# Gated norms of a transformer tower: separate waits for the gate's tables, and a reordered choice of experts

## What was changed

The gate's two tables are put first among the loads and get a semaphore `gate_loaded`; the first gate product waits for that one alone, and the other loads are waited for by SyncE and, where marks are counted, by TensorE ahead of the first count. In `choose` (L3) the marks are placed ahead of the softmax sum and its reciprocal. In `weigh` (L2) the softmax is not divided by its sum first: the chosen shares are summed, 1e-9 times the whole sum is added, and one division follows. The fillers around the second count go from 20 and 14 to 8 and 26.

```diff
+        loads = gate.loads + [x for x in loads if x not in gate.loads]
+        first, rest = len(gate.loads), len(loads) - len(gate.loads)
+        gate_loaded, loaded = ph.counts(16 * first), ph.counts(16 * rest)
...
             def _(sp):
-                for buf, name in loads:
+                for buf, name in loads[:first]:
+                    sp.dma_start(buf[:], tower.dram[name]).then_inc(gate_loaded.sem, 16)
+                for buf, name in loads[first:]:
                     sp.dma_start(buf[:], tower.dram[name]).then_inc(loaded.sem, 16)
-                sp.wait_ge(loaded.sem, loaded.at(16 * len(loads)))
+                sp.wait_ge(gate_loaded.sem, gate_loaded.at(16 * first))
+                if rest:
+                    sp.wait_ge(loaded.sem, loaded.at(16 * rest))
...
                 def judge(c):
                     if c == 0:
-                        pe.wait_ge(loaded.sem, loaded.at(16 * len(loads)))
+                        pe.wait_ge(gate_loaded.sem, gate_loaded.at(16 * first))
...
                 def count(k):
+                    if k == 0:
+                        pe.wait_ge(loaded.sem, loaded.at(16 * rest))
                     pe.wait_ge(chosen.sem, chosen.at(k + 1))
...
                 if counting is not None:
                     count(0)
-                    keep_busy(20)
+                    keep_busy(8)
                     count(1)
-                    keep_busy(14)
+                    keep_busy(26)
                     turn(0)
                     turn(1)
...
-                def invert_total(k, floor):
+                def invert_total(k):
                     step(dve.tensor_reduce(each(total, k), flat(share, k), AX, ALU.add))
-                    if floor:
-                        step(dve.tensor_scalar(each(total, k), each(total, k), floor, None, ALU.add))
                     step(dve.reciprocal(each(total, k), each(total, k)))

                 def weigh(k):
                     dve.wait_ge(exped.sem, exped.at(k + 1))
-                    invert_total(k, None)
-                    step(dve.tensor_tensor(flat(share, k), flat(share, k), to_experts(total, k), ALU.mult))
+                    step(dve.tensor_reduce(each(total, k), flat(share, k), AX, ALU.add))
                     step(dve.tensor_tensor(part(share, k), part(share, k), part(mark, k), ALU.mult))
-                    invert_total(k, 1e-9)
+                    step(dve.tensor_reduce(each(place, k), flat(share, k), AX, ALU.add))
+                    step(dve.scalar_tensor_tensor(each(total, k), each(total, k), 1e-9, each(place, k), ALU.mult,
+                                                  ALU.add))
+                    step(dve.reciprocal(each(total, k), each(total, k)))
...
                 def choose(k):
-                    dve.wait_ge(exped.sem, exped.at(k + 1))
-                    invert_total(k, None)
                     if k == 1:
                         step(dve.memset(mark[0:CHUNKS * CHUNK - COLS, CHUNKS - 1, :, :], 0.0))
                     place_marks(k).then_inc(chosen.sem, 1)
+                    dve.wait_ge(exped.sem, exped.at(k + 1))
+                    invert_total(k)
```

More of the change, by code:

```diff
@@ L259, in gated_norm_phase @@
         squared, var_made, logged, rooted, scaled = [ph.counts(TILES) for _ in range(5)]
-        loaded, cleared, judged, marked = ph.counts(16 * len(loads)), ph.counts(1), ph.counts(2), ph.counts(2)
+        loads = gate.loads + [x for x in loads if x not in gate.loads]
+        first, rest = len(gate.loads), len(loads) - len(gate.loads)
+        gate_loaded, loaded = ph.counts(16 * first), ph.counts(16 * rest)
+        cleared, judged, marked = ph.counts(1), ph.counts(2), ph.counts(2)
         exped = ph.counts(2 if needs_exp else 0)
```

## The program it belongs to

```python
# L2_ffn: NE, TOPK = 8, 2
flat = _rmsnorm(x, ln2_w).reshape(-1, Cx)
probs = jax.nn.softmax(flat @ router_w.T, axis=-1)
tp, ti = jax.lax.top_k(probs, TOPK)
tp = tp / (jnp.sum(tp, axis=-1, keepdims=True) + 1e-09)
weights = jnp.sum(tp[..., None] * jax.nn.one_hot(ti, NE, dtype=flat.dtype), axis=1)
...
# L3_ffn: E = 8
probs = jax.nn.softmax(x @ gate_w + gate_b, axis=-1)
idx = jnp.argmax(probs, axis=-1)
prb = jnp.take_along_axis(probs, idx[:, None], axis=1)[:, 0]
one_hot = jax.nn.one_hot(idx, E, dtype=jnp.float32)
pos = (jnp.cumsum(one_hot, axis=0) * one_hot).sum(-1).astype(jnp.int32) - 1
kept = pos < C
```

## Baseline

| what | value |
|---|---|
| time, median of 3 runs | 3343.57 us (3341.24 to 3367.22) |
| the profiled execution, its own time | 3340.73 us |
| its span in the trace | 3338.9 us |
| TensorE busy | 3045.4 us, 91% |
| VectorE busy | 2144.7 us, 64% |
| ScalarE busy | 1768.1 us, 53% |
| the phase's first memset in its three runs | at 539.0, 1884.4 and 3000.4 us |

### One profiled run, no edit

How to read it: one execution, slowest core, us unless ns; L and a number is a source line. 1 busy time by engine, 2 the same in 40 slices (tenths; PEclk the granted TensorE clock), 3 DMA queues, 4 the chain that set the end, 5 groups by cost and what they waited for, 6 DMA issues and landing times. The chain is left out here.

```text
span 3338.9 us, 60593 instructions
## 1 busy us (share of the span) xinstructions
PE 3045.4 (91%) x22307; PEld 1885.5 (56%) x22307; DVE 2144.7 (64%) x4177; ACT 1768.1 (53%) x3895; POOL 1174.2 (35%) x1167
## 2 busy tenths in 40 slices
PE   7999989999999999989888889996799999989999
PEld 6999857446465554357455533334466566655444
DVE  7999745016364553358568544445899999965777
ACT  1323245665756566556525433334566666655666
POOL 4666511001010011027257322223677777750000
PEclk9999989999999999999999999997899999999999
DMA  2000000000000000000000032210100000003776
GB/s 88 15 20 11 1 19 12 1 7 2 7 4 4 4 5 6 2 7 2 9 1 1 25 65 56 56 33 16 25 12 5 4 5 5 4 16 37 72 67 65
DMA packets 75645, 66.40 MB, mean 20 GB/s; under 512 B 20502, under 2 KB 70840, under 8 KB 74936
## 3 DMA queue, kind: packets, MB, share of 16 engines
q1 hardware_dynamic: 75352, 62.52, 11.0%
HBM read 55.58 MB, written 2.51 MB: 17 GB/s over the span
## 5 line engine op out<-in xcount | busy, mean ns | idle before, releaser
L707 ACT ACTIVATE p_hidden<-p_hid_ps,net_bias 128x344 f32<-128x344 f32 x816 | 382.7, 549 | 230.5 <-PE p_hid_ps L654 171.4
L680 PE MATMUL p_y_ps<-p_hidden,net_down 128*64 128x344 f32 x1632 | 287.8, 466 | 2.1 <-DVE p_hidden L756 1.9
L654 PE MATMUL p_hid_ps<-xn,net_up 64*128 64x344 f32 x1248 | 242.3, 490 | 8.1 <-PEq L316 4.6
L2785 DVE TENSOR_TENSOR p_hid<-p_silu,p_pair_ps 128x344 f32<-128x344 f32 x288 | 134.7, 509 | 172.9 <-PE p_pair_ps L2734 95.1
L756 DVE TENSOR_TENSOR p_hidden<-p_hidden,p_row 128x344 f32<-128x344 f32 x384 | 175.3, 513 | 78.3 <-ACT p_hidden L707 45.1
L2766 ACT ACTIVATE p_silu<-p_pair_ps 128x344 f32<-128x344 f32 x288 | 116.0, 454 | 201.3 <-PE p_pair_ps L2723 201.3
L1919 POOL TENSOR_TENSOR p_rot<-p_rot,p_cross 128x512 f32<-128x512 f32 x128 | 160.4, 1275 | 126.5 <-DVE p_cross L2074 126.5
L2470 POOL TENSOR_TENSOR p_qt<-p_qt,p_q_sum 97x512 f32<-97x512 f32 (+1 forms) x44 | 46.4, 1054 | 445.3 <-DVE p_q_sum L2413 445.3
L680 PEld LDWEIGHTS p_y_ps<-p_hidden,net_down 128*64 128x64 f32 x1632 | 103.7, 136 | 160.3 <-issue 49.5
L1932 POOL TENSOR_TENSOR p_prob<-p_prob,p_total 128x1024 f32<-128x1024 f32 (+1 forms) x128 | 185.5, 1470 | 12.4 <-DVE p_total L2100 12.4
L2712 POOL TENSOR_TENSOR p_weighted<-routed_hn,p_row 128x344 f32<-128x344 f32 x96 | 88.9, 946 | 262.0 <-PE p_pair_ps L2739 206.5
(11 more groups left out here) (475 smaller groups left out, 7978.2 us busy)
## 6 DMA issues: line engine op xcount, KB each, us to landing
p_row<-gated_rows SPq DMA_DIRECT2D x192, 86.0 KB, 2.9
p_row<-mark_rows SPq DMA_DIRECT2D x192, 86.0 KB, 10.6
tok_x<-in_tok_x SPq DMA_DIRECT2D x11, 384.0 KB, 3.1
out<-h SPq DMA_DIRECT2D x12, 172.0 KB, 3.4
shared_value_pairs<-shared_values SPq DMA_DIRECT2D x16, 128.0 KB, 2.5
p_swapped<-xn SPq DMA_DIRECT2D x64, 32.0 KB, 1.9
p_x<-in_tok_x SPq DMA_DIRECT2D x5, 384.0 KB, 3.1
p_kinds<-in_tok_c3w SPq DMA_DIRECT2D x1, 1280.0 KB
```

Source lines behind the costliest of these rows:

```text
L654: mm = pe.matmul(hid_ps[k % ring][:, 0:TILE], w_up[half(g), n, :], x[half(g), cols(t)], start=True, stop=not experts or by_rows)
L680: mm = pe.matmul(y_ps[u][half(g), 0:TILE], w_down[:, n, :], hid[k % hidden_ring][:], start=n == 0, stop=last and not experts)
L707: act.activation(hid[k % hidden_ring][:], hid_ps[k % ring][:, 0:TILE], func, bias=b_up[:, n:n + 1]).then_inc(act_done.sem, 1)
L2785: dve.tensor_tensor(hid[n % ring_h][g][:], silu[n % 2][g][:], c_of(n, g)[:, 0:TILE], ALU.mult).then_inc(hid_ready.sem, 1)
```

## Timing with the edit

The edit hardly moved the run time (-0.49%).

| | before | after |
|---|---|---|
| time, median of 20 runs each | 3342.06 us (3333.25 to 3370.57) | 3326.27 us (3321.28 to 3357.58) |
| the profiled execution, its own time | 3340.73 us | 3321.35 us |
| its span | 3338.9 us | 3319.5 us |

The ratio after to before is 0.9951, 95% interval 0.9932 to 0.9969: 16.4 us less (0.0049 x 3342), with 10.4 to 22.7 as its bounds.

What follows compares the result with a forecast made beforehand. The changed phase was taken as some 140 us of 3341, so only a fraction of a per cent was in reach. Terms 11.4 + 0.5 + 1.5 = 13.4 us, all on the path, gave 3330 us, range 3323 to 3340.

Steps and rivals of the forecast that it cites:

- forecast 11.4 us shorter: Second run of the phase: 4.4 us for the load wait, 5.2 for the clock, 1.8 for VectorE's shorter chain.
- 4.4 for the wait: Second run: TensorE's 4.39 us stand before the first gate product, until the experts' weights land, should nearly vanish.
- 5.2 for the clock: Second run, tiles after the wait: without the pause the clock should hold, saving an estimated 4 x 1.3 us.
- 1.8 for the weights without the first division: Second run, VectorE's chain: loses a reciprocal (0.42 us), a product (0.51) and about 0.7 us; 1.8 with gaps.
- the 1.4 us of a fast tile: Second run: a tile takes about 2.7 us at the low clock, against 1.4 later, which ScalarE sets.
- forecast 2.0 us shorter: Third run: 0.5 us from the wait for loads plus 1.5 from the earlier second count and moved fillers.
- 0.46 us of idle time: Third run: the wait for loads is only 0.46 us, entered in the sum as 0.5.
- the forecast's 2: Third run: eight fillers ahead and marks not waiting for sum and reciprocal bring the second count some 2 us forward.
- as feared: Third run: 26 fillers instead of 14 ahead of the transposes may outlast VectorE, which had kept the transposes waiting 2.13 us.
- 1.5 had been counted: Third run: gain counted for the second count some 2 us earlier, as the fillers may outlast VectorE.
- the 12 further fillers: Third run: moved behind the count; in the case for the other side they outlast VectorE by more than the count gained.
- the some 140 of the forecast: The phase's three runs, said to take together some 140 us of 3341.

## Afterwards

### Why the prediction was right, and where its terms were off

The main cause of the measured gain: in the second run of the phase TensorE no longer stops for weights that it doesn't need yet. With only the separate semaphore for the gate's tables put into the kernel before, this run took 39.20 us instead of 48.44, 9.24 of the 14.95 us that the three runs of the phase lost in the full change. Part of that is the wait (the first gate product starts 4.55 us sooner), and the rest is clock: with the wait kept, but filled with 18 useless products, the run took 43.98 us, 4.46 less. The gate's tables were issued first in this run before the change too; it was the shared semaphore that made them wait for the experts' weights.

Point by point:

- The second run of the phase was forecast 11.4 us shorter, as 4.4 for the wait, 5.2 for the clock and 1.8 for the weights without the first division. It measured 10.93: 4.55, 4.69 and 1.69. The clock's term was estimated as four tiles at 1.3 us each and was 0.5 us too large. The term for the weights hangs on the clock too: another kernel differs from the changed one only in the fillers of the third run, but in its trace the fillers ahead of the second run's first transposes took 4.88 us at a granted 0.68 instead of 3.40 at 1.00. VectorE was done as early, TensorE wasn't, and the second run took 38.48 us, only 0.72 less than with the first division.
- The forecast put the 1.4 us of a fast tile down to ScalarE. In the kernel before TensorE was shown busy in all of the 9.90 us of fast tiles and ScalarE in 8.20, so that isn't shown; the term needs only the measured 1.4.
- That the clock would hold once the pause was gone was an assumption of the forecast. It held: the granted clock in the 9.2 us behind the first gate product went from 0.50 (1.2 GHz) to 1.00 (2.4 GHz), in the full change, with the separate semaphore alone and with the filled wait alike.
- The third run was forecast 2.0 us shorter, and it was 4.06. This is the step that failed in size. The gate's wait gave 0.74 us (with the separate semaphore alone the run went from 45.62 to 44.88) where its 0.46 us of idle time had been taken. The second count came 2.3 us earlier than with the separate semaphore alone, close to the forecast's 2. The fillers behind it did outlast VectorE, as feared, but by 0.3 us only, so that the transposes started 1.9 us earlier where 1.5 had been counted.
- What the sum left out was the clock of the transposes. Before, a pause of 2.13 us stood ahead of them, and they took 5.52 us at a granted 0.69; with 26 fillers there is no pause, and they took 4.06 at 1.00, 1.5 us less. With 14 fillers behind the count, and all else as in the change, the pause came back, the transposes took 5.62 us and the run 42.80 us. The forecast counted the 12 further fillers only as a delay; in this pair of kernels they also went with the higher clock. That they keep it is likely, but not shown: 26 fillers were traced once, and behind the pause the transposes took 5.52 to 5.62 us in four traces, but 4.12 in a fifth, with 20 fillers ahead of the count and 14 behind it.
- Placing the marks ahead of the sum is worth nothing without moving the fillers: with 20 fillers ahead of the second count it began 30.64 us into the run, as with the marks in their old place (30.65). Both changes are needed for the 2.3 us.
- The first run was forecast unchanged: 38.02 and 38.06 us. The three runs took 132.08 us together before, not the some 140 of the forecast; nothing was worked out from that.
- The sum was forecast as 13.4 us, to 3330 us. The phase lost 14.95 us; the median fell by 15.8 us to 3326.27, inside the range of 3323 to 3340. That the sum came so close is in part luck: the second run was gained 0.5 us less than forecast, and the third 2.1 more. The ratio's interval, 10.4 to 22.7 us less, holds the 14.95, so that nothing outside the phase has to be credited to the change. The profiled executions differ by 4.4 us more in stages that are the same in both. The stretch between the first and the second run, whose code is the same, took 1307.3 us before, 1302.9 after, 1308.5 with the separate semaphore alone and 1306.1 with 14 fillers behind the count, so it scatters by that much.

How the gain divides among the parts of the change is read from the phase's stretches, one trace of each kernel, and one and the same code scattered by 1 to 1.7 us there. The 9.24 us of the separate semaphore are well above that. Its ratio of whole times, 0.9977 with an interval of 0.9934 to 1.002, doesn't settle them, but the shortest five of its ten times have their median 10.9 us below that of the shortest seven of thirteen before.

### What to carry to other kernels

One semaphore for all loads of a phase makes the first consumer wait for the last of them to land, even if its own was issued first: give what is needed first a semaphore of its own. Price a pause of TensorE with the slow stretch behind it as well: here 4.55 us of wait carried 4.69 us of low clock. When work is moved forward on one engine, look at what stands ahead of its consumer in the other engine's queue, here useless products, or it arrives early for nothing.

### What the runs showed of the hardware that was not expected

The clock doesn't come back at once when TensorE is fed again. After the pause of 4.39 us the kernel before ran 9.2 us at a granted 0.50, with TensorE shown busy throughout; the same stream of products, entered without the pause, ran at 1.00.

A pause isn't the only thing that low clock follows. In the third run of the kernel before TensorE is shown busy in all of the 4.0 us from 3025.0 on, at a granted 0.57. Ahead of that stood 30 gate products in 3.42 us, with no idle time between, and the granted clock was 1.00 in the 5 us up to 3025.0.

The same pause doesn't always cost the clock. Behind 2.13 us without products, the 33 transposes took 5.52, 5.53, 5.57 and 5.62 us in four kernels (a granted 0.69 or 0.70) and 4.12 us in a fifth (1.00). In the kernel with 5.53 and that with 4.12 TensorE has the same instructions ahead of the pause, the fillers included. The Trainium skill, page "TensorE: Matmul & The Clock Gate", section "Part 1: The HAM clock gate", says that the chip looks at TensorE's activity on a schedule that runs freely and doesn't begin with the kernel, so that the same program meets it at another point each time. The 4.12 us beside the 5.5 us agree with it. The first run of the phase has the same code in the changed kernel and in the three others with the separate semaphore, and its first 12 transposes took 2.66 us there and 2.52, 2.52 and 1.47 us in the others. That the schedule is the reason is not shown.
